# First unit's probabilities turned by TensorE, and five reorderings, in an eight-core attention layer

## The chip, the cores and the metric

The kernel runs on the 8 cores of one Trainium2 chip. Every core gets all keys and values and its own 256 of the 2048 queries; nothing passes between cores. The time is that of the slowest core, in device microseconds; below it the median of two runs is 288.73 us.

## The reference, cut to what matters

One attention layer with rotary positions and a logarithmic distance bias, a residual, a layer norm, a feed forward with the sign of a weight, and a second layer norm (x is 2048 by 128, 16 heads of 64, float32 throughout):

```python
qkv = (x @ qkv_w.T).reshape(Bb, Ss, 3, H, D)
q = _rope(q, c, s); k = _rope(k, c, s)
scores = jnp.einsum('bhqd,bhkd->bhqk', q, k) * SCALE
kb = -p * jnp.log1p(a * dist)                 # p, a: one number a head
attn = jax.nn.softmax(scores + kb[None], axis=-1)
out = jnp.einsum('bhqk,bhkd->bhqd', attn, v)
x = _layernorm(x + out @ out_w.T)
x = _layernorm(x + x @ sign(weight).T)
```

## The kernel before

**Units.** A core's work is 16 units u = 0 to 15: head pair u // 2 and a tile of 128 queries u % 2. A unit has two score steps i = 2u and 2u + 1, one for each half of the 2048 keys; both heads are in every step. Each engine runs its own list of instructions in order, and semaphores tie the lists together.

**One unit.** TensorE multiplies keys by queries into the four banks of sc_ps (score, L408). VectorE adds the bias from the head's table toe, writes prob and takes a minimum for each half (bias, L585, two instructions a step), then the row's maximum (L593). ScalarE takes the exponential of 128 x 2048 for each head (L779). The probabilities must then be turned, so that keys lie on partitions: VectorE transposes 32 x 32 blocks (turn_squares, L607, one instruction a head, in place), and 16 DMAs issued by SyncE (move, L284) carry the blocks to pM, whose two buffers serve even and odd units. TensorE multiplies pM by V (times_v, L428) and by the output weights (project_out, L438); VectorE adds the result to y (residual, L626). The last unit alone is turned otherwise: TensorE transposes it (turn_last, L451), and VectorE (L655) and ScalarE (L802) copy the banks to pM.

**Order of the lists.** TensorE in unit u of the main loop: times_v(u), score(2u+6), the projections of coming pairs, project_out(u), score(2u+7). Score i needs bias i - 1 for both heads, as there is one set of score banks. VectorE in its round u: bias 2u+5, both transposes of unit u+2, bias 2u+6, the inverse sums, the residual. ScalarE: exponential (u+2, head 0), copy of times_v's result, exponential (u+2, head 1), in odd units a logarithm (L766, the table toe of one head, one of three buffers), the emptying of projection banks (L717, L743), in odd units another logarithm, in even units the rotation's DMAs.

**Rotation.** Keys and queries of a pair are turned by GpSimd (L354, L355, L358, six instructions a pair). It needs a copy with halves exchanged, which four DMAs make (rotate, L250). They wait for the pair's projections and for the end of the pair before on GpSimd (k_added). ScalarE issues them, for pair 3 SyncE, after move(2).

**Before the loop.** The opening projects pair 0 plain and exchanged (Q, QR, K, KR; L372, L375) while VectorE and ScalarE work out angles, sines and cosines (L530 to L557, L749 to L754); three matmuls whose result nobody uses (L472) stand ahead of the table matmuls (L385 to L390). Then the list FILL interleaves projections of pairs 0 to 3 with scores 0 to 5. Three PSUM banks g_ps are shared in turn: a user waits until the user three places earlier has been emptied.

Of the kernel before, what the change touches and what calls it, by code (L numbers as in the profile page):

```python
# [47 lines left out]
def two_pi_parts():  # L48
# [12 lines left out]
FIRST = [("Q", 0), ("QR", 0)] + [(kind, 0, c) for c in range(4) for kind in ("K", "KR")]  # L61
# [25 lines left out]
def layer(nc, a):  # L87
    with ExitStack() as ctx:
# [80 lines left out]
        turned, turned_out = sem("turned"), [sem(f"turned_out{n}") for n in range(2)]  # L169
        pv_done, o_copied, out_done = sem("pv_done"), sem("o_copied"), sem("out_done")  # L170
# [10 lines left out]
        jobs = OPENING + [user for user in users if user[0] != "O"]  # L181
# [22 lines left out]
        def emptied(user):  # L204

            if user[0] == "O":
                return y_added, 2 * user[1] + user[2] + 1
            return proj_out, number[user] + 1
# [18 lines left out]
        last_prob = [toe[(H - 3) % TOE_RING], toe[(H - 2) % TOE_RING]]  # L227

# [27 lines left out]
        def _(sp):  # L256
# [18 lines left out]
            def move(u):  # L275
# [29 lines left out]
            move(0)  # L305
            move(1)
            for u in range(UNITS):
                move(u + 2)
                if u == 0:
                    rotate(sp, 3)  # L310
# [50 lines left out]
        def _(pe):  # L361
# [30 lines left out]

            def score(i):
# [19 lines left out]
            def times_v(u):  # L413
# [4 lines left out]
                if u < UNITS - 1:  # L418
                    for part in range(2):
                        pe.wait_ge(moved[u % 2][part], 128 * (u // 2 + 1))  # L420
# [43 lines left out]
            pe.wait_ge(xqT_in, 16)  # L464
            for job in OPENING:
                if job[0] == "K":
# [17 lines left out]
            for i, group in enumerate(FILL):  # L484
                if i == 3:
                    pe.wait_ge(wk_in, 32)
                for job in group:
# [3 lines left out]
                    project(job)  # L491
# [27 lines left out]
        def _(dve):  # L519
# [49 lines left out]
            def bias(i, h):  # L569
# [11 lines left out]
                if i >= 4:  # L581

                    dve.wait_ge(moved[u % 2][half], 128 * (u // 2))
# [18 lines left out]
            def turn_squares(u, h):  # L602
# [4 lines left out]
                vec.transpose(prob[u % 2][h], prob[u % 2][h]).then_inc(squares, 1)  # L607

# [90 lines left out]
        def _(act):  # L699
# [3 lines left out]
            act.dma_start(xqT[:], a["xqT"][:, :]).then_inc(xqT_in, 16)  # L703
            for c in range(4):
                act.dma_start(xT[:, W * c:W * c + W], a["xT"][:, W * c:W * c + W]).then_inc(xT_in[c], 16)

# [39 lines left out]
            for job in OPENING[:4]:  # L746
# [8 lines left out]
            for job in OPENING[4:]:  # L755
# [13 lines left out]
            def exponential(u, h):  # L769
# [5 lines left out]
                to, source = prob[u % 2][h], prob[u % 2][h]  # L775
                if u == UNITS - 1:
# [41 lines left out]
            for job in FILL[2][1:]:  # L818
                empty(job)
            logarithm(2)  # L820
            for job in FILL[3][:3]:
                empty(job)
            exponential(1, 0)
            empty(FILL[3][3])
            exponential(1, 1)
            logarithm(3)
            for job in FILL[3][4:]:
                empty(job)
            rotate(act, 2)
            for job in FILL[4]:  # L830
                empty(job)
            logarithm(4)
            for job in loop_job[0]:
                empty(job)
            for u in range(UNITS):
# [7 lines left out]
                if u:  # L843
# [71 lines left out]
```

## Time and profile before

| | before |
|---|---|
| median of the runs | 288.73 us (288.25, 289.22) |
| profiled execution | 291.26 us, span of its slowest core (core 2) 289.5 us |
| spans of the eight cores | 278.7 to 289.5 us |
| busy on core 2 | TensorE 253.3, VectorE 191.3, ScalarE 160.4, GpSimd 115.6 us |

All rows below are of core 2, the slowest. Times in them are microseconds from the start of its span. In a timeline row the first number is the start, the second the length from first to last instruction of the row, xN the count; what stands in brackets is the idle time of the engine before it and what ended it.

### The profile page before, as it was taken

To read this page: it belongs to the slowest core of one execution; us is meant where nothing else is said; L and a number is where in the kernel's file an instruction comes from. 1 tells how busy PE (TensorE), PEld (TensorE's weight loads), DVE (VectorE), ACT (ScalarE), POOL (GpSimd) and SP (SyncE) were. 2 spreads that over 40 slices of the span, in tenths; PEclk is the share of its full clock that TensorE was granted. 3 is DMA by queue.
4 is the path that set the end of the run, shared out by engine and by line. 5 is a ranking of instruction groups with operands and counts; after the bars stand their busy time and mean duration, and the time that the engine had idled before them with its cause. 6 is when DMAs were issued, how large, how long until landed. Compare 5 with 4: busy or idle time off the path is not lost.

```text
span 289.5 us, 4720 instructions; the slowest of 8 cores (278.7 to 289.5 us)
## 1 busy us (share of the span) xinstructions
PE 253.3 (88%) x1762; PEld 161.5 (56%) x1762; DVE 191.3 (66%) x297; ACT 160.4 (55%) x205; POOL 115.6 (40%) x56
## 2 busy tenths in 40 slices
PE   0899899969679999979999999998779797979991
PEld 0434346327446666646576657575546373749980
DVE  4838649754757687477767777787758565773255
ACT  1177878948308672685459636871927072617231
POOL 1140039805960398079307940794299000000000
PEclk9998888868868888868888888999979576888885
DMA  4993051799477985997598779779997755748000
GB/s 128 236 261 79 1 124 43 177 246 217 106 182 172 215 177 124 228 203 165 116 216 194 182 181 208 175 165 219 227 202 183 178 117 131 160 112 188 2 3 18
DMA packets 26599, 45.33 MB, mean 157 GB/s; under 512 B 5712, under 2 KB 8912, under 8 KB 25808
## 3 DMA queue, kind: packets, MB, share of 16 engines
q1 hardware_dynamic: 24608, 37.39, 56.6%
q10 hardware_dynamic: 1968, 7.64, 11.2%
q8 instruction: 14, 0.23, 0.4%
q14 instruction: 9, 0.07, 0.1%
HBM read 5.16 MB, written 0.13 MB: 18 GB/s over the span
## 4 chain that ended last, share of the span: by engine, by line
PE 52%; POOL 11%; ACT 9%; DMA 7%; issue 7%; DVE 5%; SPq 4%; ACTq 4%; DVEq 0%; POOLq 0%
PE o_ps L428 15%; PE sc_ps L408 14%; PE g_ps L375 8%; PE g_ps L379 6%; DMA rot_t<-raw_t 5%; ACT prob_t L779 5%; POOL raw_t L358 4%; POOL raw_t L354 4%; POOL rot_t L355 4%; ACTq L250 3%; DVE prob_t L585 3%; SPq L284 3%; DMA xqT_t<-xqT 2%; ACT toe_t L766 2%; PE g_ps L438 2%
## 5 line engine op out<-in xcount | busy, mean ns | idle before, releaser
L585 DVE CUSTOM_DVE_ANT_0 prob_t<-sc_ps,toe_t 128x1024 f32<-128x1024 f32 x64 | 76.5, 1213 | 36.7 <-PE sc_ps L408 36.7
L779 ACT ACTIVATE prob_t<-prob_t,neg_max_t,neg_p_t 128x2048 f32<-128x2048 f32 x30 | 62.7, 2089 | 60.7 <-DVE neg_max_t L593 48.9
L408 PE MATMUL sc_ps<-raw_t 64*128 64x512 f32 x256 | 80.7, 757 | 15.4 <-DVE neg_max_h_t L585 15.3
L607 DVE STREAM_TRANSPOSE prob_t<-prob_t 128x2048 f32<-128x2048 f32 x30 | 68.8, 2310 | 27.6 <-ACT prob_t L779 27.6
L354 POOL TENSOR_TENSOR raw_t<-raw_t,rope_t_t 128x1152 f32<-128x1152 f32 x14 | 37.0, 2640 | 95.2 <-DMA rot_t<-raw_t 72.1
L428 PEld LDWEIGHTS o_ps<-pM_t,v_t 128*64 128x64 f32 x1024 | 65.4, 155 | 14.9 <-issue 13.7
L428 PE MATMUL o_ps<-pM_t,v_t 128*64 128x128 f32 x1024 | 69.7, 303 | 0.0
L408 PEld LDWEIGHTS sc_ps<-raw_t 64*128 64x128 f32 x256 | 28.2, 229 | 42.9 <-issue 41.5
L379 PEld LDWEIGHTS g_ps<-wv_t,xM_t 128*128 128x128 f32 x256 | 35.7, 215 | 18.6 <-issue 18.6
L379 PE MATMUL g_ps<-wv_t,xM_t 128*128 128x128 f32 x256 | 38.8, 307 | 0.0
L358 POOL TENSOR_TENSOR raw_t<-raw_t,rot_t 128x1152 f32<-128x1152 f32 x14 | 36.9, 2634 | 1.1
L355 POOL TENSOR_TENSOR rot_t<-rot_t,rope_t_t 128x1152 f32<-128x1152 f32 x14 | 36.9, 2638 | 0.0
L375 PE MATMUL g_ps<-xT_t,wk_t 128*128 128x512 f32 x56 | 33.2, 698 | 2.6 <-ACT v_t L717 1.8
L766 ACT ACTIVATE toe_t<-dist_t,a_all_t 128x2176 f32<-128x2176 f32 (+2 forms) x18 | 34.0, 1899 | 0.0
L743 ACT ACTIVATE raw_t<-g_ps 128x512 f32<-128x512 f32 x31 | 18.3, 595 | 12.9 <-PE g_ps L375 8.9
L717 ACT ACTIVATE v_t<-g_ps 128x512 f32<-128x512 f32 x32 | 18.5, 592 | 10.9 <-PE g_ps L379 10.8
L626 DVE SCALAR_TENSOR_TENSOR y_t<-g_ps,inv_sum_t,y_t 128x128 f32<-128x128 f32 x32 | 11.1, 347 | 7.3 <-PE g_ps L438 6.6
L375 PEld LDWEIGHTS g_ps<-xT_t,wk_t 128*128 128x128 f32 x56 | 10.3, 217 | 9.1 <-issue 5.2
L787 ACT ACTIVATE o_sb_t<-o_ps 128x128 f32<-128x128 f32 x16 | 4.3, 269 | 13.5 <-PE o_ps L428 13.5
L438 PEld LDWEIGHTS g_ps<-wo_t,o_sb_t 64*128 64x128 f32 x64 | 5.8, 213 | 10.4 <-issue 9.8
L438 PE MATMUL g_ps<-wo_t,o_sb_t 64*128 64x128 f32 x64 | 8.9, 356 | 3.1 <-ACT v_t L717 2.1
L593 DVE TENSOR_SCALAR neg_max_t<-neg_max_h_t,p_all_t 128x1 f32<-128x1 f32 x32 | 8.7, 273 | 1.2
(96 smaller groups left out, 131.0 us busy)
## 6 DMA issues: line engine op xcount, KB each, us to landing
pM_t<-prob_t SPq DMA_DIRECT2D x240, 128.0 KB, 2.4
rot_t<-raw_t ACTq DMA_DIRECT2D x20, 288.0 KB, 5.7
rot_t<-raw_t SPq DMA_DIRECT2D x8, 144.0 KB, 2.6
rot_t<-raw_t SPq DMA_DIRECT2D x4, 288.0 KB, 4.7
xT_t<-xT ACTq DMA_DIRECT2D x4, 256.0 KB, 10.7
dist_t<-distances SPq DMA_DIRECT2D x1, 576.0 KB, 12.0
v_t<-wv SPq DMA_DIRECT2D x2, 256.0 KB, 11.5
dist_t<-distances SPq DMA_DIRECT2D x1, 512.0 KB, 13.7
```

Of the source, the lines that this page charges most:

```text
L354: nc.gpsimd.tensor_tensor(r, r, half_of(cos_t, half), ALU.mult).then_inc(pool_step, 1)
L355: nc.gpsimd.tensor_tensor(t, t, half_of(sin_t, half), ALU.mult).then_inc(pool_step, 1)
L358: nc.gpsimd.tensor_tensor(r, r, t, ALU.add).then_inc(k_added, 1)
L375: mm = nc.tensor.matmul(bank, w, xT[:, W * job[2]:W * job[2] + W], start=True, stop=True)
L379: mm = nc.tensor.matmul(bank[:, P * i:P * i + P], xM[:, P * n:P * n + P], wv[:, P * job[1]:P * job[1] + P], start=True, stop=True)
L408: mm = nc.tensor.matmul(sc_ps[:, 2 * h + c], k[rows, qt, HALF:HK], k[rows, half, W * c:W * c + W], start=True, stop=True)
L428: mm = nc.tensor.matmul(o_ps[D * h:D * h + D, 0:P], v_sb[pair % V_RING][:, n, D * h:D * h + D], pM[:, u % 2, h, :, n, :], start=(n == 0), ...
L438: nc.tensor.matmul(general(("O", u, h))[:, 0:DM], o_sb[u % 2][rows, :], wo[rows, u // 2, :], start=True, stop=True).then_inc(out_done, 1)
L585: vec.tensor_tensor_reduce(prob[u % 2][h][:, HALF * half:HALF * half + HALF], sc_ps[:, 2 * h:2 * h + 2].rearrange("p a b -> p (a b)"), toe ...
L607: vec.transpose(prob[u % 2][h], prob[u % 2][h]).then_inc(squares, 1)
L766: sca.activation(toe[n % TOE_RING][:, c0:c1], dist[:, c0:c1], ACT.Ln, scale=a_all[:, n:n + 1], bias=1.0).then_inc(logged, 1)
L779: sca.activation(to, source, ACT.Exp, bias=neg_max[:, u % 2, h:h + 1], scale=neg_p[:, 2 * (u // 2) + h:2 * (u // 2) + h + 1], accum_out=ro ...
```

## The change

1. **Unit 0 is turned by TensorE.** Its exponentials write to pM's buffer of odd units, free then; eight new jobs T0 to T7 in FILL, four transposes each, turn it into g_ps banks; VectorE copies T0 to T3 and ScalarE T4 to T7 to pM's even buffer. Its two block transposes and 16 DMAs are gone. T0 to T3 stand ahead of score(3), T4 to T7 ahead of Q2. Move(1) waits for all eight, times_v(0) for the copies, and bias 4 and 5 for unit 0's exponentials instead of its DMAs. ScalarE empties Q2, K20 and K21 between unit 1's exponentials (one bank before), K22 and K23 behind them.
2. **Opening.** The first keys' input is loaded ahead of the queries'; K, KR of the first quarter are projected and emptied ahead of Q, QR; ScalarE takes the sines after two emptied banks instead of four; the three unused matmuls are gone.
3. **Rotations.** Pair 3's DMAs go into the middle of move(2), after its first eight; pair 2's go behind the emptying of K30, K31 and Q3.
4. **One logarithm.** That of head 4 goes from ahead of the loop to behind exponential (2, head 1).
5. **Three late units.** In VectorE's rounds u = 9, 10, 11 the second head's block transpose goes behind bias 2u+6.

```diff
-FIRST = [("Q", 0), ("QR", 0)] + [(kind, 0, c) for c in range(4) for kind in ("K", "KR")]
+FIRST = [("K", 0, 0), ("KR", 0, 0), ("Q", 0), ("QR", 0)] + [(kind, 0, c) for c in (1, 2, 3) for kind in ("K", "KR")]
...
-    [("V", 0, 1), ("V", 0, 2), ("V", 0, 3)],
-    [("Q", 2), ("K", 2, 0), ("K", 2, 1), ("K", 2, 2), ("K", 2, 3)],
+    [("V", 0, 1), ("V", 0, 2), ("V", 0, 3)] + [("T", g) for g in range(4)],
+    [("T", g) for g in range(4, 8)] + [("Q", 2), ("K", 2, 0), ("K", 2, 1), ("K", 2, 2), ("K", 2, 3)],
...
+        first_prob = [pM[:, 1, h].rearrange("p i n q -> p (i n q)") for h in range(2)]
+        def first_to(g):
+            n = 4 * (g % 4)
+            return pM[:, 0, g // 4, :, n:n + 4].rearrange("p i n q -> p n i q")
...
-                sp.wait_ge(squares, 2 * u + 2)
+                sp.wait_ge(squares, 2 * u)
+                if u == 1:
+                    sp.wait_ge(first_turned, 8)
...
+                    if u == 2 and r == 2:
+                        rotate(sp, 3)
...
+            def turn_first(g):
+                pe.wait_ge(exp_done, g // 4 + 1)
+                wait_for_bank(pe, ("T", g))
+                for i in range(4):
+                    n = 4 * (g % 4) + i
+                    mm = nc.tensor.transpose(general(("T", g))[:, P * i:P * i + P],
+                                             first_prob[g // 4][:, P * n:P * n + P], ident[:])
+                mm.then_inc(first_turned, 1)
...
                 if job == TABLES[0]:
-                    pe.wait_ge(proj_out, 4)
-                    for _ in range(3):
-                        nc.tensor.matmul(sc_ps[:, 3], w_first[:, 0], xT[:, 0:W], start=True, stop=True)
...
-                if i >= 4:
-                    dve.wait_ge(moved[u % 2][half], 128 * (u // 2))
+                if u == 2:
+                    dve.wait_ge(exp_done, h + 1)
+                elif u > 2:
+                    dve.wait_ge(moved[u % 2][half], moved_by(u - 2))
...
-            for h in range(2):
-                turn_squares(0, h)
+            for g in range(4):
+                dve.wait_ge(first_turned, g + 1)
+                vec.tensor_copy(first_to(g), first_bank(g)).then_inc(first_out[0], 1)
...
-                for h in range(2):
-                    turn_squares(u + 2, h)
+                turn_squares(u + 2, 0)
+                if not between(u):                     # between: u = 9, 10, 11
+                    turn_squares(u + 2, 1)
                 for h in range(2):
                     bias_and_maximum(2 * u + 6, h)
+                if between(u):
+                    turn_squares(u + 2, 1)
...
-            for job in OPENING[:4]:
+            for job in OPENING[:2]:
                 empty(job)
...
             logarithm(2)
-            for job in FILL[3][:3]:
+            for g in range(4, 8):
+                act.wait_ge(first_turned, g + 1)
+                sca.activation(first_to(g), first_bank(g), ACT.Copy).then_inc(first_out[1], 1)
+            keys = FILL[3][4:]
+            exponential(1, 0)
+            for job in keys[:3]:
                 empty(job)
-            exponential(1, 0)
-            empty(FILL[3][3])
             exponential(1, 1)
+            for job in keys[3:]:
+                empty(job)
             logarithm(3)
-            for job in FILL[3][4:]:
+            for job in FILL[4]:
                 empty(job)
             rotate(act, 2)
-            for job in FILL[4]:
-                empty(job)
-            logarithm(4)
```

## Rows read from the trace of the kernel before

**Rows 1.** Windows: stretch, busy time per engine, granted clock, DMA share, GB/s.

```profile
120.00:135.00 15.00, 13.25 (x94) 8.84 (x94) 10.52 (x15) 11.53 (x13) 10.42 (x5) 0.74 0.87 182
...
145.00:174.00 29.00, 28.67 (x216) 18.76 (x216) 21.20 (x31) 18.02 (x21) 15.70 (x6) 0.81 0.82 188
...
188.00:201.00 13.00, 11.79 (x112) 7.82 (x110) 10.63 (x16) 6.82 (x9) 10.33 (x4) 1.00 0.82 186
```

**Rows 2.** Timeline of the opening, TensorE, VectorE and ScalarE.

```profile
9.92 3.62 PE L375 MATMUL sc_ps<-xT_t,raw_t 128*128 128x512 f32 x4
...
12.51 0.46 DVE L541 TENSOR_SCALAR prob_t<-prob_t 128x576 f32<-128x576 f32 x1
...
15.31 0.70 ACT L749 ACTIVATE prob_t<-prob_t 128x576 f32<-128x576 f32 x1
...
17.01 2.89 PE L472 MATMUL sc_ps<-xT_t,raw_t 128*128 128x512 f32 x6
...
18.36 0.46 DVE L557 TENSOR_SCALAR prob_t<-prob_t 128x576 f32<-128x576 f32 x1
...
19.84 1.35 PE L390 MATMUL sc_ps<-prob_t,sel_t 32*128 32x512 f32 x4
```

**Rows 3.** Timeline of the FILL stage, 45 to 65 us.

```profile
45.80 4.50 DVE L607 STREAM_TRANSPOSE prob_t<-prob_t 128x2048 f32<-128x2048 f32 x2
...
46.81 2.39 PE L408 MATMUL sc_ps<-raw_t 64*128 64x512 f32 x8
...
47.83 0.59 ACT L717 ACTIVATE v_t<-g_ps 128x512 f32<-128x512 f32 x1
...
55.13 2.09 ACT L779 ACTIVATE prob_t<-prob_t,neg_max_t,neg_p_t 128x2048 f32<-128x2048 f32 x1
...
59.58 1.19 DVE L585 CUSTOM_DVE_ANT_0 prob_t<-sc_ps,toe_t 128x1024 f32<-128x1024 f32 x1
...
59.83 3.82 ACTq L250 DMA_DIRECT2D rot_t<-raw_t  x4
...
62.07 3.51 PE L408 MATMUL sc_ps<-raw_t 64*128 64x512 f32 x8 [1.41 <-DVE neg_max_h_t L585]
```

**Rows 4.** Timeline of the end: the last unit turned by TensorE, and a copy.

```profile
266.66 2.28 PE L451 MATMUL sc_ps<-ident_t,toe_t 128*128 128x128 f32 x16
...
267.92 0.69 DVE L655 COPY pM_t<-sc_ps 128x512 f32<-128x512 f32 x1 [0.85 <-PE sc_ps L451]
```

**Rows 5.** One line, L284: length of an issue (ns, min/median/max), landing.

```profile
L284 SPq DMA_DIRECT2D pM_t<-prob_t x240: 585/600/2417, 50.3 to 265.0; - x120
...
DMA to landing us min/median/max: 2.3/2.4/8.1
```

**Rows 6.** Timeline of the rotations of pairs 2 to 4, 81 to 127 us.

```profile
81.57 2.61 POOL L358 TENSOR_TENSOR raw_t<-raw_t,rot_t 128x1152 f32<-128x1152 f32 x1
...
89.86 4.63 SPq L250 DMA_DIRECT2D rot_t<-raw_t  x4
...
99.73 4.43 PE L428 MATMUL o_ps<-pM_t,v_t 128*64 128x128 f32 x64
...
114.74 3.76 ACTq L250 DMA_DIRECT2D rot_t<-raw_t  x4
...
125.56 1.53 PE L375 MATMUL g_ps<-xT_t,wk_t 128*128 128x512 f32 x2 [1.75 <-ACT v_t L717]
```

**Rows 7.** Timeline of the late units, 204 to 247 us.

```profile
204.82 4.55 DVE L607 STREAM_TRANSPOSE prob_t<-prob_t 128x2048 f32<-128x2048 f32 x2 [1.45 <-ACT prob_t L779]
...
211.95 3.58 PE L408 MATMUL sc_ps<-raw_t 64*128 64x512 f32 x8 [1.80 <-DVE neg_max_h_t L585]
...
226.43 3.78 PE L408 MATMUL sc_ps<-raw_t 64*128 64x512 f32 x8 [2.77 <-DVE neg_max_h_t L585]
...
237.68 2.10 ACT L766 ACTIVATE toe_t<-dist_t,a_all_t 128x2176 f32<-128x2176 f32 x1
...
242.53 3.68 PE L408 MATMUL sc_ps<-raw_t 64*128 64x512 f32 x8 [1.57 <-DVE neg_max_h_t L585]
```

More of the change, by code:

```diff
@@ L169, in layer @@
         turned, turned_out = sem("turned"), [sem(f"turned_out{n}") for n in range(2)]
+        first_turned, first_out = sem("first_turned"), [sem(f"first_out{h}") for h in range(2)]
         pv_done, o_copied, out_done = sem("pv_done"), sem("o_copied"), sem("out_done")
@@ L180, in layer @@
         use = {user: k for k, user in enumerate(users)}
-        jobs = OPENING + [user for user in users if user[0] != "O"]
+        jobs = OPENING + [user for user in users if user[0] not in ("O", "T")]
         number = {job: n for n, job in enumerate(jobs)}
@@ L207, in emptied @@
                 return y_added, 2 * user[1] + user[2] + 1
+            if user[0] == "T":
+                return first_out[user[1] // 4], user[1] % 4 + 1
             return proj_out, number[user] + 1
@@ L304, in _ @@
                                  half_of(raw[1], half)[32 * src:32 * src + 32]).then_inc(rot_in[half], 16)
-            move(0)
             move(1)
@@ L417, in times_v @@
                     pe.wait_ge(o_copied, u)
-                if u < UNITS - 1:
+                if u == 0:
+                    for h in range(2):
+                        pe.wait_ge(first_out[h], 4)
+                elif u < UNITS - 1:
                     for part in range(2):
-                        pe.wait_ge(moved[u % 2][part], 128 * (u // 2 + 1))
+                        pe.wait_ge(moved[u % 2][part], moved_by(u))
                 for n in range(NB):
@@ L463, in _ @@
             pe.wait_ge(w_first_in, 16)
-            pe.wait_ge(xqT_in, 16)
             for job in OPENING:
+                if job == ("Q", 0):
+                    pe.wait_ge(xqT_in, 16)
                 if job[0] == "K":
@@ L490, in _ @@
                         pe.wait_ge(xM_done, 4)
-                    project(job)
+                    if job[0] == "T":
+                        turn_first(job[1])
+                    else:
+                        project(job)
                 score(i + 1)
@@ L607, in turn_squares, with between @@
                 vec.transpose(prob[u % 2][h], prob[u % 2][h]).then_inc(squares, 1)
+            def between(u):
+                return UNITS - 7 <= u < UNITS - 4
             def invert(u):
@@ L754, in _ @@
             sca.activation(sin_q, ang, ACT.Sin).then_inc(sines, 1)
-            for job in OPENING[4:]:
+            for job in OPENING[2:]:
                 empty(job)
@@ L775, in exponential @@
                 to, source = prob[u % 2][h], prob[u % 2][h]
+                if u == 0:
+                    to = first_prob[h].rearrange("p (n r k) -> p n r k", n=NB, r=4)
+                    source = source.rearrange("p (r n k) -> p n r k", r=4, n=NB)
                 if u == UNITS - 1:
@@ L817, in _ @@
             exponential(0, 1)
-            for job in FILL[2][1:]:
+            for job in FILL[2][1:3]:
                 empty(job)
             logarithm(2)
-            for job in FILL[3][:3]:
+            for g in range(4, 8):
[4 more added lines that the diff above has]
+            for job in keys[:3]:
                 empty(job)
-            exponential(1, 0)
-            empty(FILL[3][3])
             exponential(1, 1)
+            for job in keys[3:]:
+                empty(job)
             logarithm(3)
-            for job in FILL[3][4:]:
+            for job in FILL[4]:
                 empty(job)
             rotate(act, 2)
-            for job in FILL[4]:
-                empty(job)
-            logarithm(4)
             for job in loop_job[0]:
@@ L842, in _ @@
                     logarithm(u + 4)
-                if u:
+                if u == 0:
+                    logarithm(4)
+                else:
                     for job in loop_job[u]:
```

9 lines of the change are left out of this document (6 added, 3 removed).

## The prediction

> **What bounds the kernel now.** I read the spans of the cores first, then the chain that ended last and the windows of core 2 for stretches where TensorE is not full, then the timeline of those. In the middle TensorE itself sets the pace: it is busy 28.67 of 29.00 us between 145 and 174 us [rows 1]. So whatever moves the start of the main loop moves everything behind it, as long as nothing new comes late. There are four places where TensorE is not the bound. In the opening the table matmuls wait for sines and cosines; unused matmuls fill the time [rows 2]. In FILL score(5) waits for bias 4 [rows 3]. Near 124 us TensorE waits for ScalarE to empty a bank, and ScalarE is late since it had waited with pair 4's rotation for GpSimd [rows 6]. From 205 us on no projections of keys are left, and each second score waits for a bias that stands behind two block transposes [rows 7]. A wait costs twice: a score behind one takes 3.5 to 3.8 us [rows 3, 7] where one without takes 2.39 [rows 3], that is, TensorE has fallen from 2.4 toward 1.2 GHz while it waited.
>
> **The opening.** The sine (15.31) stands behind four emptied banks, while its angles are there at 12.51 + 0.46 = 12.97 [rows 2]. With two banks ahead of it, it starts at 12.97 if KR's first quarter is emptied by then. That pair of matmuls takes 3.62 us and began at 9.92 without waiting for its load [rows 2]; its load now stands ahead of the queries', whose matmuls came first, so it begins between 8 and 9.92 and is emptied between 12.2 and 14.1. From the sine's start to the last cosine are 18.36 + 0.46 - 15.31 = 3.51 us [rows 2]: ready at 16.5 (17.6 at worst). TensorE has the same projections to do and is free when the unused matmuls began, 17.01. The tables start near 17.2 instead of 19.84 [rows 2]: **-2.6 us** (-2.2 to -2.8). The unused matmuls cost nothing to drop if no idle time takes their place; if 2 us did, the price is a wait's, 3.51 - 2.39 = 1.1 us [rows 3]. The Trainium skill, "TensorE: Matmul & The Clock Gate", section on the HAM clock gate, says that the array's clock is at half rate unless activity releases it. By that rule alone dropping the filler would take the 1.1 us off the gain.
>
> **Turning unit 0.** On core 2's old time axis (the shift of 2.6 us comes off at the end). A group of four transposes costs 2.28 / 4 = 0.57 us [rows 4], eight 4.6. T0 runs at 46.8, but T1 and T2 need the banks of the last two V projections, emptied by ScalarE behind an exponential, the last at 47.83 + 0.59 = 48.42 [rows 3]. With T2 and T3 behind it score(3) starts at 49.6 instead of 46.81, 2.8 later. VectorE loses two transposes (4.50 us, to 50.30 [rows 3]) and gets four copies of 0.69 [rows 4], done by about 50.4; but bias 3, which started right behind the transposes, now waits for score(3) until 52.1: the 4.5 us taken off VectorE had covered score(3) and buy nothing. T4 to T7 (2.3 us) follow on TensorE, and ScalarE copies them, 0.6 each by its copy of the same size [rows 3], until 55.0. Exponential (1, 0) starts there, ends at 57.1, three emptied banks (about 1.5 us) follow, and exponential (1, 1) starts at 58.6 instead of 55.13 [rows 3]: 3.5 later. Its transpose, bias 4 (59.58) and score(5) (62.07) [rows 3] are later by the same. As TensorE now has transposes in the time in which it waited, score(5) runs in 2.4 instead of 3.51 us and ends 2.4 later. Pair 2's rotation and the emptying of K30, K31, Q3 keep to that, as does the loop's first unit: **+2.4 us**. Bounds: all eight groups uncovered is +4.6; if ScalarE's copies and emptied banks overlap the rest better, +0.5, the 4.6 less the wait and the lost clock that they fill (1.41 + 1.1 [rows 3]) and what the gaps around it leave. I take the step sum. The 16 DMAs saved (16 x 0.64 us of SyncE, issue and gap [rows 5]) are worth nothing there: bias 4 waited for the transposes, not for them. Head 4's logarithm (2.1 us [rows 7]) leaves ScalarE's list ahead of the first loop projections, without which these would be later by as much; its new place has only idle time behind it, and its table is needed four biases later. Cost nothing; if that cover were gone, 2.1.
>
> **Rotations.** Pair 2's DMAs go out at about 65.5 - 2.6 = 62.9 instead of 59.83 [rows 3], so GpSimd ends pair 2 near 81.57 + 2.61 + 3.1 = 87.3 [rows 6]. SyncE has issued eight DMAs of move(2) by about 84.1 and stands there, with the other eight queued behind the wait, until 87.3; the four of pair 3 then take 4.63 us [rows 6] and end at 91.9 instead of 94.5, **2.5 earlier**. The other eight follow until 97.0 and land 2.4 later [rows 5], at 99.4; times_v(2), which needs them, starts at 99.73 [rows 6]. This fits with nothing to spare. GpSimd then ends pair 3 2.5 us earlier, ScalarE issues pair 4 at 112.2 instead of 114.74 [rows 6], and the 1.75 us wait at 123.8 [rows 6] goes. With it goes most of the lower clock there: 0.74 in 120 to 135 us against 0.81 [rows 1], 15 x (1 - 0.74 / 0.81) = 1.3 us. Together **-3.0 us** (0 if the eight DMAs or pair 2 come late, -3.1 at best).
>
> **Late units.** In round 9 both transposes end at 209.37 and bias 24 stands behind them; score(25) starts at 211.95 [rows 7]. With one ahead, the bias could come 2.3 us earlier. In rounds 9 and 11 its second head also needs a logarithm, which stands on ScalarE behind exponential (u+2, 1): in round 11 it ends at 237.68 + 2.10 = 239.8 [rows 7], the half bias (1.2 [rows 3]) ends at 241.0, and score(29) starts at 241.1 instead of 242.53 [rows 7], 1.4 earlier; in round 9 likewise about 1.6, in round 10 the full 2.3. Order: 5.3. The waits of 1.80, 2.77 and 1.57 us [rows 7] shrink to half a microsecond or less, so that the three scores of 3.58, 3.78 and 3.68 should come near 2.39 [rows 3, 7]: 3.9 at best; I take 3.0, as projections and the output still leave gaps. What is late next: the delayed transpose delays its move. It ends near 212.4 in round 9, and 16 x 0.64 + 2.4 = 12.7 us [rows 5] later, at 225.1, the blocks have landed; times_v(11), at 230.2 now [rows 7], would want them near 224 to 225. It fits within a microsecond. **-8.3 us** (-3 where the clock and part of the order fail, to -11).
>
> **Sum.** -2.6 + 2.4 - 3.0 - 8.3 = **-11.5 us**. The profiled execution of 291.26 us would be 279.8, its span 278.0. The runs' median lies 2.5 us below the profiled one, so the time is **277.2 us**. By bounds: -2.8 + 0.5 - 3.1 - 11 = -16.4 to -2.2 + 4.6 + 0 - 3 = -0.6. Cores that are faster now have the same late waits and gain too, so core 2 should stay the slowest.
>
> **Rivals.** (a) The late units give half: the scores stay at 3.6 us, as the projections still leave TensorE idle, or the moves take over; then 4 to 5 us less, **281.5 us**. For it: three gaps of TensorE there are not VectorE's. Against it: the order alone removes 1.4 to 2.3 in each round. (b) The clock is held down. Core 2 has 0.81 between 145 and 174 us and 1.00 between 188 and 201 [rows 1]; a fuller late stage may lose that. The stretch from 188 to 201 at 0.81 would take 11.79 x (1.00 / 0.81 - 1) = 2.8 us more [rows 1], and up to twice that if 1.00 lasts into round 10: 4 us, **281.2 us**. The Trainium skill, same page and section, describes a peak-current limiter that holds a die at 13/16 while three of its cores run dense matmuls. By that rule, with which 0.81 agrees, a denser kernel loses its stretches at 1.00. (c) The order does not do what it is for: ScalarE's logarithm and the emptied V banks release score(25) and score(29), and pair 2's late rotation eats the gain near 124; then only the opening less FILL and 2 to 3 us are left, **286 us**. (d) Slower than before: SyncE's new wait inside move(2). The second half of unit 2's blocks lies behind pair 2's rotation on GpSimd, so each microsecond by which that comes later than 87.4 delays times_v(2) by one, and TensorE, full from there on, gives none back. From 11.5 us on the change loses: **290 us and more**. Against it: a landing time of 8.1 is the longest that the moves show [rows 5], against 2.4.
>
> **How the numbers follow.** Forecast 277.2 (273 to 281): 0.52. (a) 0.14, (b) 0.09, (c) 0.19, (d) 0.06. Two per cent of 288.73 are 5.8 us, about what a measurement tells from no change: under 283.0 is faster. There lie the forecast, (b) and 0.09 of (a): 0.70. The same: the rest of (a), (c) and 0.02 of (d): 0.26. Slower, over 294.5: 0.04. The range takes in the forecast's own, (a), (b) and the half of (c) below its middle: 272 to 286.
>
> **What would show it.** The table matmuls near 17.2 us and no wait ahead of them; score(3) starting behind the transposes and score(5) without a wait of over a microsecond; a gap in SyncE's issues in the middle of move(2), near 3 us, and times_v(2) not waiting for a DMA; no wait for a V bank near 122; score(25), (27), (29) starting within half a microsecond of project_out and taking about 2.4 us; from score(25)'s start to score(29)'s end 27 to 28 us, where 211.95 to 246.2 are 34 now [rows 7]. Wrong would be: a wait of times_v on pM's DMAs in unit 2 or 11 to 14, scores that still take 3.6 us, or another core as the slowest.

## The result, and the profile after

The changed kernel takes **286.06 us** (median of 11 runs, 281.23 to 288.53); the kernel before, run beside it, 290.29. The ratio of the compared runs is **0.977** (95%: 0.970 to 0.984): 2.3% less time, or 282.0 us on the 288.73 shown above, where the forecast was 277.2, 4.0% less. The medians count executions in which some cores ran at a lower clock, the ratio leaves them out; so the median lies just beyond the end of the predicted range (272 to 286) and the 282.0 inside it, though outside the forecast's own 273 to 281. Run again beside other kernels (f0 below), the same two gave 0.986 (0.979 to 0.993). Both intervals lie below 1; a gain of 2% or more is not shown, as both reach past 0.980.

The slowest core is another one now. Columns: span, mean granted clock.

```profile
core 0: 283.4 us, clock 0.825
...
core 6: 284.4 us, clock 0.859
```

Before, cores 2 and 3 had the low clock (core 2: 289.5 us, 0.818); now cores 0 and 1 have it. So the rows of before, all of core 2, are set against **core 0**, its like. Its windows answer to [rows 1]:

```profile
120.00:135.00 15.00, 14.74 (x108) 9.67 (x110) 11.45 (x16) 11.82 (x16) 11.80 (x5) 0.81 0.85 196
145.00:174.00 29.00, 28.75 (x222) 19.07 (x220) 21.58 (x33) 17.90 (x21) 15.72 (x6) 0.81 0.84 192
188.00:201.00 13.00, 11.79 (x110) 7.82 (x108) 10.62 (x16) 6.82 (x9) 9.28 (x4) 1.00 0.85 191
```

TensorE's wait between 120 and 135 us is gone, and the granted clock there is higher (0.74 before, 0.81 now). The other two stretches are as they were. The opening and FILL on core 0, for [rows 2] and [rows 3] (timeline):

```profile
13.01 0.68 ACT L795 ACTIVATE prob_t<-prob_t 128x576 f32<-128x576 f32 x1 [0.44 <-DVE prob_t L575]
...
17.55 1.35 PE L412 MATMUL sc_ps<-prob_t,sel_t 32*128 32x512 f32 x4 [1.32 <-ACT rot_t L789]
...
47.49 2.39 PE L439 MATMUL sc_ps<-raw_t 64*128 64x512 f32 x8
49.82 2.33 PE L420 MATMUL g_ps<-ident_t,pM_t 128*128 128x128 f32 x16
...
62.92 4.08 ACTq L269 DMA_DIRECT2D rot_t<-raw_t  x4
63.02 2.39 PE L439 MATMUL sc_ps<-raw_t 64*128 64x512 f32 x8 [0.20 <-DVE neg_max_h_t L622]
```

The sine starts at 13.01 instead of 15.31, the tables at 17.55 instead of 19.84 (behind a wait of 1.32 us that the forecast had not expected), score(5) waits 0.20 instead of 1.41 us and takes 2.39 instead of 3.51. The rotations, for [rows 6]:

```profile
86.06 2.64 POOL L380 TENSOR_TENSOR raw_t<-raw_t,rot_t 128x1152 f32<-128x1152 f32 x1
88.78 3.37 SPq L269 DMA_DIRECT2D rot_t<-raw_t  x4
...
101.60 4.43 PE L462 MATMUL o_ps<-pM_t,v_t 128*64 128x128 f32 x64 [1.21 <-DMA pM_t<-prob_t]
...
113.47 4.63 ACTq L269 DMA_DIRECT2D rot_t<-raw_t  x4
...
125.48 1.23 PE L397 MATMUL g_ps<-xT_t,wk_t 128*128 128x512 f32 x2
```

No bank is waited for at 125.48 now, but times_v(2) at 101.60 waits for DMAs. It does so on all eight cores, for 1.21 to 3.53 us; before it waits on none. On core 2, where it waits 3.02 us, the chain of work that ended last, followed back from the last instruction, runs through that wait (start, length, what):

```profile
85.14 1.35 SPq L269
...
86.53 1.35 SPq L309
...
92.38 3.40 DMA pM_t<-prob_t
...
95.92 5.67 PE o_ps L462 x64
```

The moves themselves, for [rows 5], and a group of transposes at the end, for [rows 4], are as before (core 0):

```profile
L309 SPq DMA_DIRECT2D pM_t<-prob_t x224: 585/599/2232, 60.6 to 260.8; - x112
...
DMA to landing us min/median/max: 2.3/2.4/8.2
```

```profile
260.39 2.28 PE L485 MATMUL sc_ps<-ident_t,toe_t 128*128 128x128 f32 x16
```

Rounds 9 to 12, for [rows 7]:

```profile
208.36 1.23 DVE L622 CUSTOM_DVE_ANT_0 prob_t<-sc_ps,toe_t 128x1024 f32<-128x1024 f32 x1 [1.59 <-DMA pM_t<-prob_t]
...
210.88 3.78 PE L439 MATMUL sc_ps<-raw_t 64*128 64x512 f32 x8 [1.10 <-DVE neg_max_h_t L622]
...
223.72 2.39 PE L439 MATMUL sc_ps<-raw_t 64*128 64x512 f32 x8
...
236.28 2.39 PE L439 MATMUL sc_ps<-raw_t 64*128 64x512 f32 x8 [0.22 <-DVE neg_max_h_t L622]
...
250.19 3.51 PE L439 MATMUL sc_ps<-raw_t 64*128 64x512 f32 x8 [2.00 <-DVE neg_max_h_t L622]
```

score(27) and score(29) run at 2.39 us with a wait of 0.22 us at most; score(25) still waits, as its bias now waits for DMAs, and takes 3.78. And on the slowest core, 6, times_v(14) waits 3.24 us for DMAs. The chain that ended last there is SyncE's row of issues:

```profile
236.57 2.23 DVE prob_t L644
238.82 0.59 SPq L309
...
260.55 0.60 SPq L309
261.19 2.32 DMA pM_t<-prob_t
263.65 6.43 PE o_ps L462 x64
```

From the end of a transpose to times_v(14) the chain holds nothing but 31 issues of two moves, most of them 0.64 us apart, and a landing. Five of the eight cores have that wait, 0.35 to 3.98 us. Over the span SyncE's queue has 12% of this chain, 4% before.

**By stages.** The starts of times_v(u) on all eight cores give the mean time of each stage:

| us, mean of eight cores | before | changed |
|---|---|---|
| span's start to times_v(0) | 66.6 | 67.1 |
| times_v(0) to times_v(4) | 60.1 | 60.3 |
| times_v(4) to times_v(8) | 56.9 | 57.1 |
| times_v(8) to times_v(12) | 58.4 | 53.0 |
| times_v(12) to times_v(15) | 29.2 | 31.4 |

All of the gain is made in one stage, and 2.2 of the 5.4 us are given back in the next. The mean span falls by 2.5 us (283.6 to 281.2), the longest by 5.1 (289.5 to 284.4). On core 0 against its like, core 2 of before, times_v(2) starts 1.87 us later, times_v(4) 1.15 earlier, times_v(12) 7.54 and times_v(15) 6.07 earlier.

### The profile page after: what moved, and what is told of

Its sections match the earlier page's. It is cut to its first block, busy times and chain, and to the rows that moved or that the text cites. A ratio compares the mean times of both kernels' runs of the same rounds, so it can differ in the third digit from the quotient of the medians.

```text
span 284.4 us, 4770 instructions; the slowest of 8 cores (277.0 to 284.4 us)
## 1 busy us (share of the span) xinstructions
PE 245.5 (86%) x1788; PEld 161.6 (57%) x1788; DVE 189.0 (66%) x299; ACT 162.6 (57%) x209; POOL 115.2 (40%) x56
## 3 DMA queue, kind: packets, MB, share of 16 engines
q1 hardware_dynamic: 23328, 35.29, 54.7%
## 4 chain that ended last, share of the span: by engine, by line
PE 50%; SPq 12%; DMA 10%; ACT 9%; POOL 6%; issue 5%; DVE 4%; ACTq 3%; DVEq 0%; POOLq 0%
PE o_ps L462 16%; PE sc_ps L439 13%; SPq L309 11%; PE g_ps L397 8%; PE g_ps L401 5%; DMA pM_t<-prob_t 5%; ACT prob_t L828 3%; DMA xT_t<-xT 3%; DMA rot_t<-raw_t 2%; ACTq L269 2%; POOL raw_t L380 2%; POOL raw_t L376 2%; POOL rot_t L377 2%; DVE prob_t L644 2%; ACT toe_t L812 2%
## 5 line engine op out<-in xcount | busy, mean ns | idle before, releaser
L828 ACT ACTIVATE prob_t<-prob_t,neg_max_t,neg_p_t 128x2048 f32<-128x2048 f32 x28 | 58.6, 2092 | 52.4 <-DVE neg_max_t L630 38.2
L439 PE MATMUL sc_ps<-raw_t 64*128 64x512 f32 x256 | 75.5, 713 | 10.3 <-DVE neg_max_h_t L622 10.3
L644 DVE STREAM_TRANSPOSE prob_t<-prob_t 128x2048 f32<-128x2048 f32 x28 | 64.4, 2311 | 25.8 <-ACT prob_t L828 25.8
L462 PEld LDWEIGHTS o_ps<-pM_t,v_t 128*64 128x64 f32 x1024 | 67.1, 158 | 20.1 <-issue 19.2
L462 PE MATMUL o_ps<-pM_t,v_t 128*64 128x128 f32 x1024 | 71.3, 308 | 6.1 <-DMA pM_t<-prob_t 6.1
L439 PEld LDWEIGHTS sc_ps<-raw_t 64*128 64x128 f32 x256 | 26.9, 214 | 34.8 <-issue 27.8
L397 PE MATMUL g_ps<-xT_t,wk_t 128*128 128x512 f32 x56 | 31.7, 664 | 2.8 <-ACT wv_t L766 1.5
L397 PEld LDWEIGHTS g_ps<-xT_t,wk_t 128*128 128x128 f32 x56 | 9.7, 208 | 8.3 <-issue 2.4
L397 PE MATMUL sc_ps<-xT_t,raw_t 128*128 128x512 f32 x4 | 3.8, 1094 | 10.5 <-DMA xT_t<-xT 10.5
## 6 DMA issues: line engine op xcount, KB each, us to landing
dist_t<-distances SPq DMA_DIRECT2D x1, 512.0 KB, 11.5
```

The source lines that it names most:

```text
L397: mm = nc.tensor.matmul(bank, w, xT[:, W * job[2]:W * job[2] + W], start=True, stop=True)
L439: mm = nc.tensor.matmul(sc_ps[:, 2 * h + c], k[rows, qt, HALF:HK], k[rows, half, W * c:W * c + W], start=True, stop=True)
L462: mm = nc.tensor.matmul(o_ps[D * h:D * h + D, 0:P], v_sb[pair % V_RING][:, n, D * h:D * h + D], pM[:, u % 2, h, :, n, :], start=(n == 0), ...
L828: sca.activation(to, source, ACT.Exp, bias=neg_max[:, u % 2, h:h + 1], scale=neg_p[:, 2 * (u // 2) + h:2 * (u // 2) + h + 1], accum_out=ro ...
```

## The experiments

| run | ratio to before (95%) | median, before's | to tv(0) | tv 0 to 4 | tv 8 to 12 | tv 12 to 15 |
|---|---|---|---|---|---|---|
| changed kernel | 0.977 (0.970, 0.984) | 286.06, 290.29 | 67.1 | 60.3 | 53.0 | 31.4 |
| e1_rot3_behind | 0.970 (0.963, 0.978) | 281.71, 289.2 | 65.4 | 60.2 | 52.7 | 31.2 |
| e2_first_by_dma | 0.973 (0.967, 0.979) | 280.55, 289.2 | 65.4 | 58.4 | 51.9 | 31.8 |
| e3_late_as_before | 0.989 (0.983, 0.994) | 285.26, 289.2 | 66.2 | 59.6 | 57.4 | 28.8 |
| e4_opening_as_before | 0.991 (0.987, 0.996) | 286.51, 289.2 | 66.7 | 60.7 | 53.2 | 31.6 |
| f0_after_again | 0.986 (0.979, 0.993) | 278.86, 281.46 | 65.0 | 58.4 | 52.5 | 30.2 |
| f1_best_rot3_by_gpsimd | 0.975 (0.970, 0.979) | 278.34, 281.46 | 64.2 | 59.7 | 52.0 | 30.0 |
| f2_late_moves_by_gpsimd | 0.978 (0.974, 0.983) | 276.94, 281.46 | 66.0 | 58.2 | 51.9 | 29.0 |
| f3_all_rot_by_gpsimd | 0.979 (0.973, 0.985) | 275.26, 281.46 | 64.6 | 54.8 | 52.1 | 29.6 |
| g1_half_of_late_moves | 0.989 (0.983, 0.994) | 281.13, 281.55 | 64.6 | 54.4 | 60.6 | 29.8 |
| g2_and_round_12 | 1.010 (1.003, 1.017) | 284.58, 281.55 | 64.0 | 55.0 | 59.9 | 33.2 |
| g3_with_part_1 | 1.006 (1.002, 1.011) | 284.00, 281.55 | 65.8 | 55.0 | 59.2 | 29.9 |
| g4_without_late_order | 1.016 (1.010, 1.023) | 287.18, 281.55 | 64.3 | 54.9 | 62.6 | 29.6 |

Runs with the same letter shared one chip and one set of runs of before; in f and g most cores had 0.92 to 0.97 as mean clock, in e mostly 0.86. So compare stages within a letter. tv is times_v. The ratio of f1 rests on two executions of the changed side, those of e1, f0, f2, f3, g1, g2 and g4 on three each.

**e1**, the changed kernel with pair 3's rotation behind move(2):

```diff
-                    if u == 2 and r == 2:
-                        rotate(sp, 3)
...
+                if u == 0:
+                    rotate(sp, 3)
```

> The changed kernel with pair 3's rotation back behind all 16 DMAs of move(2). Theory A (the queue): the last eight DMAs of move(2) stand behind SyncE's wait for GpSimd and behind the rotation's four issues, and times_v(2) waits for them. Then times_v(2) starts within 0.1 us of score(9)'s end on every core (a wait of 1.2 to 3.0 us in the changed kernel), pair 3's rotation is issued only about 1 us later, as GpSimd ends pair 2 when move(2) is nearly out, and the time falls by 1 to 3 us, to a ratio of 0.966 to 0.973 to the kernel before. Rival B (the traffic): the DMAs land late because rotation and move share the DMA engines, wherever they stand in the queue; times_v(2) still waits over 1 us and the ratio stays at 0.977. Rival C: the pair 3 rotation really needs its early place; TensorE then waits 2 us or more for a V bank near 122 us again, and the ratio rises to 0.98 to 0.985.

0.970, in theory A's range, with an interval that overlaps the changed kernel's. The wait of times_v(2) is gone on all eight cores, as theory A said; the bank's wait is back on all eight (1.99 to 2.84 us), as rival C said, and core 0's ScalarE shows who carries it:

```profile
109.53 3.99 ACTq L269 DMA_DIRECT2D rot_t<-raw_t  x4
113.62 2.09 ACT L827 ACTIVATE prob_t<-prob_t,neg_max_t,neg_p_t 128x2048 f32<-128x2048 f32 x1 [8.10 <-issue]
...
120.90 0.60 ACT L762 ACTIVATE v_t<-g_ps 128x512 f32<-128x512 f32 x1
```

ScalarE stands for 8.10 us around pair 4's rotation, its exponentials and then the emptying of the V bank come late, and TensorE waits 2.84 us for that. tv 0 to 4 is 60.2 us against 60.3: the part of the change that moved rotation 3 changed one wait for another of the same size. A gain in time over the changed kernel is not shown.

**e2**, part 1 undone (unit 0 turned by VectorE and 16 DMAs, as before), all else kept (of the edit, the list FILL):

```diff
-    [("V", 0, 1), ("V", 0, 2), ("V", 0, 3)] + [("T", g) for g in range(4)],
-    [("T", g) for g in range(4, 8)] + [("Q", 2), ("K", 2, 0), ...],
+    [("V", 0, 1), ("V", 0, 2), ("V", 0, 3)],
+    [("Q", 2), ("K", 2, 0), ...],
```

> The changed kernel with its first part undone: unit 0 is turned by VectorE and 16 DMAs as before; opening, rotations, logarithm and late units stay as changed. Theory A (the prediction's step: turning unit 0 on TensorE costs 2.4 us ahead of the loop): times_v(0) starts about 66.9 us on cores whose clock is at 0.81 from 20 us on, 2.4 to 3 us earlier than the 69.8 of the changed kernel, pair 2's rotation goes out 3 us earlier and the middle of move(2) waits less, so that times_v(2) is 4 to 5 us earlier; the ratio to the kernel before falls to 0.960 to 0.968. Rival B: the part is worth its 4.5 us of VectorE and 16 DMAs; without it times_v(0) is not earlier, unit 2's bias waits for unit 0's DMAs, and the ratio rises to 0.98 to 0.99.

0.973, between the ranges of the two theories, against 0.977 of the changed kernel: inside the intervals. times_v(0) starts as in e1 in the mean, though two cores here lose some 4 us ahead of score(0) to a low clock (see the opening, below). times_v(2) still waits on six of the eight cores, 2.81 us on core 0; so part 1 alone doesn't make that wait; the rotation in the middle of move(2) does, as e1 has none.

**e3**, the late transposes in the order of before:

```diff
-                return UNITS - 7 <= u < UNITS - 4
+                return False
```

> The changed kernel with the late units' order as before (both block transposes ahead of the bias in rounds 9 to 11). By the traces the late order is worth 4.9 us (times_v(9) to the end, on cores of like clock), not the 8.3 of the prediction, as round 9 gives nothing: its bias waits for the DMAs that empty its half of prob and then for a logarithm. Theory A: score(27) and score(29) wait about 2 us again and take 3.5 us or more; the time rises by 4 to 6 us, the ratio to 0.991 to 0.998. Rival B: later starts and a different clock, not the order, gave the late microseconds; the ratio stays within 0.975 to 0.985.

0.989, between the ranges of the two theories. Against the changed kernel's 0.977 the order would be worth 1.2% of the time, against its 0.986 (f0) 0.3%; both pairs of intervals overlap, so these runs don't settle it, and g4 does. The stages show 4.4 us gained from tv 8 to 12 and 2.7 given back from 12 to 15. times_v(14) still waits here on five cores, 0.72 to 1.42 us, where before it waits on none; so the late order makes that wait longer, but is not its only cause.

**e4**, the opening of before, with the three unused matmuls:

```diff
-FIRST = [("K", 0, 0), ("KR", 0, 0), ("Q", 0), ("QR", 0)] + ...
+FIRST = [("Q", 0), ("QR", 0)] + ...
...
+                    for _ in range(3):
+                        nc.tensor.matmul(sc_ps[:, 3], w_first[:, 0], xT[:, 0:W], start=True, stop=True)
```

> The changed kernel with the opening as before: queries' input and projections first, four banks emptied ahead of the sine, three unused matmuls. Theory A: the tables start 2.0 to 2.6 us later and all up to times_v(1) with them; of this the wait of times_v(2) absorbs 1.2 us or more where it is there, so that the time rises by 0.5 to 2.6 us, the ratio to 0.978 to 0.986. Rival B (the filler keeps the clock up): without it the tables and the first projections run at a lower clock, and putting it back loses less than 1 us or gains; ratio 0.973 to 0.978.

0.991, above both theories' ranges. Beside the changed kernel's 0.977 the opening is worth 4.2 us, beside its 0.986 (f0, below) 1.6, with intervals that overlap; the tables start at 19.4 us here in the mean of the cores, at 17.9 in the changed kernel, and e4's times_v(0) at 66.7 against e1's 65.4. So 1.4 us at the tables are shown; what they are worth in time stays open.

**f0**, the changed kernel again, beside f1 to f3:

> The changed kernel once more, beside the experiments that build on it, so that they share one chip and one set of runs. Theory A (the opening is worth what the tables show, 1.6 us between the median cores of the runs with either opening, and the kernel with the opening as before came out at 0.9914): this run at 0.984 to 0.989. Theory B (the opening is worth more than the tables show, some 4 us): 0.973 to 0.980.

0.986, in theory A's range: with e4's 0.991 the opening would be worth 1.6 us, near what the tables show (19.4 us against 17.7 here).

**f2**, the changed kernel with GpSimd, idle by then, issuing the last four DMAs of move(13) and move(14):

```diff
-                    for i in range(4):
-                        sp.dma_start(pM[32 * r:32 * r + 32, u % 2, :, i]...
+                    if u < UNITS - 3 or r < 3:
+                        blocks(sp, u, r, moved[u % 2][r // 2])
...
+            for u in (UNITS - 3, UNITS - 2):                # GpSimd, behind pair 7
+                pool.wait_ge(squares, 2 * u)
+                pool.wait_ge(pv_done, u - 1)
+                blocks(pool, u, 3, late_moved[u % 2])
```

> The changed kernel, with the last four of the sixteen DMAs of move(13) and of move(14) issued by GpSimd, which has no work after some 224 us. Theory A (SyncE is the bound at the end: 33 issues without a gap from 235.8 to 261.5, and times_v(14) starts 2 us behind the last of them): eight issues fewer of 0.64 end SyncE's row 2.6 to 5 us earlier, times_v(14) loses its wait on the eight cores, and the time falls by 2 to 5 us against the changed kernel, a ratio to it of 0.982 to 0.993. Theory B (the wait is for the DVE's squares or for landing): times_v(14) stays within 1 us of where it was and the ratio is 0.997 to 1.004. Theory C (an issue by GpSimd is so much dearer than SyncE's 0.6 us that its four land last): times_v(14) waits longer, ratio over 1.005.

0.978 against 0.986 (the intervals overlap a little), tv 12 to 15 29.0 against 30.2 us. SyncE's queue on core 0, first f0, then f2:

```profile
204.50 46.87 SPq L309 DMA_DIRECT2D pM_t<-prob_t  x62
251.47 0.54 SPq L337 DMA_DIRECT2D rope_t_t<-ffnT  x1
```

```profile
204.47 40.61 SPq L276 DMA_DIRECT2D pM_t<-prob_t  x53
245.18 1.73 SPq L349 DMA_DIRECT2D rope_t_t<-ffnT  x1
```

The last move is out 6.3 us earlier. times_v(14) waits for no DMA on six of the eight cores and 0.26 and 0.37 us on the others; in f0 it waits on six, 0.20 to 2.52 us. f0's core 1 has this:

```profile
248.49 5.38 PE L462 MATMUL o_ps<-pM_t,v_t 128*64 128x128 f32 x64 [2.16 <-DMA pM_t<-prob_t]
```

That times_v takes 5.38 us besides, where one at full clock takes 3.71: the granted clock is 1.00 up to 248.5 us and 0.69 from there to 254. SyncE's row was the bound at the end (theory A). The Trainium skill, "Perfetto Trace Analysis", section "DMA Optimizations", says that balancing DMAs over the engines that can issue them may help where the issuing engine is the bottleneck; this run agrees (29.0 against 30.2 us), and g1 shows the limit.

**f1**, e2 with f2's late moves, and pair 3's rotation issued by GpSimd itself, behind pair 2:

```diff
-                    if u == 2 and r == 2:
-                        rotate(sp, 3)
...
+                        if pair in BY_POOL:                 # [3]; in f3 [2, 3, 4, 5, 6, 7]
+                            rotate(pool, pair)
+                            pool.wait_ge(rot_by_pool, 64 * (BY_POOL.index(pair) + 1))
```

> The kernel without part 1 (unit 0 turned by DMA as before; opening, logarithm and late order as in the change), with pair 3's rotation issued by GpSimd itself behind pair 2, and GpSimd's share of move(13) and move(14) as in the run before. Theory A (times_v(2) waited only since SyncE stood behind GpSimd in the middle of move(2)): times_v(2) 14 to 14.7 us behind times_v(1) on every core, no DMA wait, times_v(4) as early as with the rotation inside move(2); with the late moves the ratio to before is 0.955 to 0.966, against 0.9726 of the same kernel with both on SyncE. Theory B (the wait only passes on: V's bank or GpSimd's pair 3 late again): 0.967 to 0.977.

0.975, in theory B's range. Its times_v(2) waits for 0.53 us at most, on core 0 not at all, and the bank's wait is back, longer than ever (4.44 to 5.82 us on the eight cores; core 0):

```profile
106.81 3.91 ACTq L252 DMA_DIRECT2D rot_t<-raw_t  x4
...
117.78 2.08 PE L395 MATMUL g_ps<-xT_t,wk_t 128*128 128x512 f32 x2 [4.44 <-ACT v_t L741]
```

**f3**, f1 with all rotations issued by GpSimd, none by ScalarE:

> As the run before, with all rotations of pairs 2 to 7 issued by GpSimd, none by ScalarE or SyncE. Theory A (ScalarE's waits of 4 to 5 us ahead of a rotation lie off the path once pair 3 is early): within 0.4% of the run before. Theory B (they hold the emptying of V's and K's banks): faster than the run before by 0.5% or more. Theory C (GpSimd's own issuing makes each pair's K late): slower by 0.5% or more, with scores that wait for GpSimd.

Now neither wait is left (0.26 us on one core): tv 0 to 4 takes 54.8 us against 59.7, as theory B said, and the same projection waits 0.17 us (core 0; 0.18 at most on the others):

```profile
110.29 2.00 POOL L252 DMA_DIRECT2D rot_t<-raw_t  x4 [0.59 <-POOL raw_t L374]
117.39 1.12 PE L395 MATMUL g_ps<-xT_t,wk_t 128*128 128x512 f32 x2 [0.17 <-ACT v_t L741]
```

So the wait for V's bank came from ScalarE's standing with a rotation in its list, whoever issues pair 3's. In time it is a draw with f1 (0.979 against 0.975, the intervals overlap). Of the 4.9 us 2.1 are lost again from times_v(4) to times_v(8) (54.7 against 52.6); the profiled executions keep the rest to the end, the ratio doesn't show it, and why stays open.

**g1**, f3 with every second group of four DMAs of moves 11 to 14 on GpSimd:

```diff
-                    if u < UNITS - 3 or r < 3:
+                    if not (shared(u) and r % 2):           # shared: u = 11 to 14
```

> Without part 1, all rotations by GpSimd, and every second group of four DMAs of move(11) to move(14) by GpSimd, beside SyncE's, where the two runs before gave GpSimd four of sixteen in move(13) and move(14) alone. In those the row maximum of unit 15 waited for a bias that waited 0.2 to 0.8 us for the DMAs of move(13), and score(31) 3.2 to 3.6 us for that maximum. Theory A (issuing is what the late moves cost): a half's DMAs are out in 2.6 us instead of 5.1, no bias and no times_v from 11 on waits for pM, times_v(8) to times_v(15) takes 1 to 2.5 us less than in the run with GpSimd's four, 79 to 80.5 at full clock; ratio to before 0.970 to 0.976. Theory B (the transposes and the exponentials set the pace): within 0.5 us of it, ratio 0.976 to 0.983.

Both theories fell: 0.989, beside f3's 0.979 (which had other runs of before; the intervals just overlap), and 60.6 us from tv 8 to 12, where f3 has 52.1. Core 0, GpSimd, VectorE and TensorE:

```profile
209.93 2.63 POOL L377 TENSOR_TENSOR raw_t<-raw_t,rot_t 128x1152 f32<-128x1152 f32 x1
212.51 4.31 POOL L262 DMA_DIRECT2D pM_t<-prob_t  x8
```

```profile
217.21 1.22 DVE L606 CUSTOM_DVE_ANT_0 prob_t<-sc_ps,toe_t 128x1024 f32<-128x1024 f32 x1 [6.44 <-DMA pM_t<-prob_t]
```

```profile
219.73 3.78 PE L432 MATMUL sc_ps<-raw_t 64*128 64x512 f32 x8 [6.21 <-DVE neg_max_h_t L606]
```

Half of move(11) stood behind pair 7 on GpSimd until 212.51; the bias that overwrites unit 11's buffer waited 6.44 us for it. In f2 and f3 the work given to GpSimd came some 15 us after its last sum. g2 to g4 share this loss (tv 8 to 12 near 60), and are compared with g1 alone.

**g2**, g1 with the late order in round 12 too:

```diff
-                return UNITS - 7 <= u < UNITS - 4
+                return UNITS - 7 <= u < UNITS - 3
```

> As the run before, with the late order in round 12 too: unit 14's second transpose behind the bias of step 30 and 31. Theory A (score(31)'s wait is the second transpose, 2.3 us, ahead of those biases): that wait falls from 3.2 to 3.6 to some 1.2 us, the ratio falls by 0.004 to 0.008 against the run before. Theory B (the bias waits for move(13) or the exponentials, not for the transpose, and move(14) goes out 2.4 us later, so that times_v(14) waits): within 0.3%, or slower.

1.010 against 0.989, theory B: score(31)'s wait on core 0 is 0.8 us shorter (2.84 in g1), and unit 14's move, which is later now, makes times_v(14) wait, 1.77 to 4.64 us on all eight cores (core 0):

```profile
242.51 3.68 PE L432 MATMUL sc_ps<-raw_t 64*128 64x512 f32 x8 [2.02 <-DVE neg_max_h_t L606]
...
257.62 6.38 PE L452 MATMUL o_ps<-pM_t,v_t 128*64 128x128 f32 x64 [3.64 <-DMA pM_t<-prob_t]
```

**g3**, g1 with part 1:

> The changed kernel's four parts all kept (unit 0 turned by TensorE), with all rotations by GpSimd and half of the late moves by GpSimd, as in the first run of this call, which lacks only part 1. Theory A (part 1 costs 1 to 2.5 us: it puts pair 2's rotation behind four more copies of ScalarE): slower than the first run of this call by 0.4 to 0.9%, with GpSimd's pair 2 starting at 67.5 or later against 65 to 67.4 us. Theory B (part 1 is worth nothing either way once nobody waits in the middle of move(2)): within 0.3%.

1.006 against 0.989, 1.8%, more than theory A's 0.9%. Times_v(0) is 1.2 us later in the mean; of the 5 us in time the profiled executions show no more (times_v(15) 0.5 us later). Part 1 loses; how much stays open.

**g4**, g1 with the late transposes as before:

> As the first run of this call, with the late transposes in the order of before. Theory A (the late order gives 3 to 5 us, and gave less in the changed kernel since SyncE's row took some back): slower than the first run of this call by 1.2 to 1.9%. Theory B (with the late moves shared out, an early move is worth more than an early bias, and the late order gives little): within 0.5%.

1.016 against 0.989, more than theory A's 1.9%; the profiled executions show 2.0 us of it (tv 8 to 12: 62.6 and 60.6). The order pays, here without giving back (tv 12 to 15: 29.6 and 29.8).

## Why the prediction was right or wrong, point by point

- **Opening, −2.6**: −2.3 on the like core, −1.5 in the mean of the tables' starts. Two terms were mis-sized. One is the load of the first keys, whose matmuls were to begin between 8 and 9.92 us. Six cores do so at 7.8 to 8.5, core 4 only at 9.99 and core 6, the slowest, at 10.54, so that its tables start 0.7 us later than before (19.76 instead of 19.06):

```profile
10.54 3.75 PE L397 MATMUL sc_ps<-xT_t,raw_t 128*128 128x512 f32 x4 [10.54 <-DMA xT_t<-xT]
```

  The other is the price of the dropped matmuls, 1.1 us in the prediction. Of the 96 core profiles without them (this kernel and eleven experiments) seven show the table matmuls near half speed behind a wait of 0.81 to 1.93 us, and score(0) 11 to 12 us after the tables instead of 7.1: 4 us lost on such a core. None of the 16 profiles with them has that; but at seven in 96, sixteen without one would come about three times in ten, so that the unused matmuls prevent it is not shown. Nor does each such wait do it: core 0 waited 1.32 us and had 0.81 from there on. Core 5 of the changed kernel:

```profile
17.89 1.13 PE L412 MATMUL sc_ps<-prob_t,sel_t 32*128 32x512 f32 x4 [1.05 <-ACT rot_t L789]
...
25.50 3.78 PE L397 MATMUL g_ps<-xT_t,raw_t 128*128 128x512 f32 x4
29.21 2.42 PE L439 MATMUL sc_ps<-raw_t 64*128 64x512 f32 x8
```

  The projections at 25.50 take 3.78 us where other cores need 1.98 to 2.39: the granted clock is 0.50 from 20 to 30 us, TensorE's level of 1.2 GHz. The Trainium skill, "TensorE: Matmul & The Clock Gate", "Part 1: The HAM clock gate", has the array at half rate unless activity releases it; these seven cores agree.
- **Turning unit 0, +2.4**: +2.1 on the like core (from the tables to times_v(0), 52.2 us instead of 50.1), its steps within half a microsecond of what was said. On the cores whose granted clock is 1.00 from 20 to 45 us it is +1.0 (47.3 instead of 46.3). Opening and turning together are −0.16 us on the like core, −0.2 predicted; that they agree so well is luck, as two errors of 0.3 cancel.
- **Rotations, −3.0**: the step that failed. "This fits with nothing to spare": pair 2 ended at 88.70 instead of 87.3, since the last part of its copy landed 7.8 us after its issue instead of 6.1 (what delayed it is not shown); the twelve issues behind it took 9.8 us, as said (88.78 to 98.6); the last landed 2.9 us later instead of 2.4. That makes 101.6 instead of 99.4, and times_v(2) waited: the mechanism of rival (d), which costs 1.9 us against before. The longest landing of 8.1 us, which the prediction held against (d), spoke for it. The V bank gave −3.0 on the like core (+1.85 at times_v(3), −1.15 at times_v(4)), so net −1.0. Only three other cores of before had more than a microsecond of the V bank's wait (2.33, 2.04, 1.16; the rest 0.30 or less): the mean of eight, times_v(0) to times_v(4), is +0.2.
- **Late units, −8.3**: mis-sized, −4.9 on the like core (times_v(8) to times_v(15)), −3.2 in the mean. On core 0 rounds 10 and 11 did what was said, clock and all. Round 9 gave nothing, as bias 24 waited for unit 10's blocks, some of them issued while pair 7's rotation moved, at 1.4 to 2.1 us each. And the prediction followed the delayed moves only as far as times_v(11). Move(13) starts only behind unit 13's late transpose, and a move's issues take 10.3 us; move(14) follows without a pause, and times_v(14) waits for it. f2, with fewer issues there, takes most of that wait away, and g2, with one more late transpose, makes it longer.
- **"Cores that are faster now … gain too"**: hardly. The two cores of the lowest clock went from 288.7 to 283.0 us in the mean, the other six from 282.0 to 280.6, and the slowest is now core 6, at 0.859, with the late load and both new waits (2.84 us at times_v(2), 3.24 at times_v(14)).
- **"Four places where TensorE is not the bound"**: a fifth, its longest wait behind the load at the start, is not among them. In round 0 score(7) waits for bias 6, which stands behind both transposes of unit 2 (core 2, before):

```profile
76.82 2.31 DVE L607 STREAM_TRANSPOSE prob_t<-prob_t 128x2048 f32<-128x2048 f32 x1 [1.74 <-ACT prob_t L779]
79.06 1.19 DVE L585 CUSTOM_DVE_ANT_0 prob_t<-sc_ps,toe_t 128x1024 f32<-128x1024 f32 x1
...
81.55 3.48 PE L408 MATMUL sc_ps<-raw_t 64*128 64x512 f32 x8 [4.57 <-DVE neg_max_h_t L585]
```

  This wait is 4.56 to 5.02 us on every core of every kernel here. Whether the late order would shorten it was not tried.
- **The other rivals.** (a), half of the late units' gain, came about for the second of its reasons, the moves; its 281.5 us is nearest to the 282.0, but by luck, as the rotations' miss is in that too. (b), the clock held down, did not: core 0 has the levels of [rows 1] in the stretches named. (c) did not come.
- **The sum, −11.5**: −6.1 on the like core (opening and turning −0.2, rotations −1.0, late units −4.9), 6.7 less by the ratio. Of the prediction's own signs of being wrong three came: waits of times_v in units 2 and 14, a score(25) of 3.78 us, and another slowest core. From score(25)'s start to score(29)'s end core 0 needs 27.8 us, as it said.

Of the versions run beside the changed kernel f1 to f3 are the best; they beat before by 2.1 to 2.5%, and f1's interval lies just below the changed kernel's (0.979 and lower against 0.979 and higher). e1 and e2 have ratios as low (0.970, 0.973) in a set of their own. The opening with one or two of its unused matmuls was not tried.

## What to carry to other kernels

Before a transfer is moved ahead of another on one queue, take what its engine will wait for at that place and follow everything behind it to its reader; an engine in whose list a waiting transfer stands (ScalarE here) delays all its other work, and an engine that is idle anyway is a better place, from the moment at which it is idle. Delaying one link of a steady chain is checked at the chain's end, not one unit on. And a wait that only the slowest core shows is worth what it costs there, no more: look at the others before booking it.

## What the runs showed of the hardware

- An issue by GpSimd took 0.54 us at the median for the blocks of a move (f2; 0.77 at most) and 0.49 for a rotation (f3), one by SyncE 0.60, so GpSimd's is no dearer; its blocks landed in 3.8 us at the median, SyncE's of the same stretch, from 220 us on, in 3.0 (f2).
- A granted clock of 0.81 came to pairs of cores: 0 and 1 here and 2 and 3 before had it from 20 us on, the others later. From 160 to 180 us of g3 cores 6 and 7 have 0.81 and cores 4 and 5 of the same die 1.00 (means of the span 0.880, 0.881 beside 0.953, 0.960); in g4 the means are 0.859 and 0.850 on cores 4 and 5 beside 0.929 and 0.931 on 6 and 7. The changed kernel had 0.825 to 0.867 in its first profile and 0.95 to 0.97 on six cores in f0, so the kernel alone does not set it. The Trainium skill, "TensorE: Matmul & The Clock Gate", "Part 1: The HAM clock gate", tells of a limiter that takes a whole die to 13/16. The level agrees with the 0.81 of the windows; the grouping by die does not agree with g3 and g4, and here the measurement decides.
